# Cross attention in a decoder layer: a second, transposed score product with minus the maximum in its contraction, and normalisation after the values are weighed

## The chip, the cores and the metric

One core of one Trainium2 chip runs the whole program. The metric is the device time of one launch in microseconds (us). Engines are named as the profile does: PE (TensorE) multiplies matrices and reads its stationary operand by separate weight loads (PEld), ACT is ScalarE, DVE is VectorE, POOL is GpSimd, SP only issues DMAs here.

## The reference, cut to what matters

One decoder layer: x + attention, then x + cross attention, then x + mixture of experts, with a layer norm ahead of each. All is float32. The change is in the second part, which is, for B = 4 batches, 8 heads of 32 rows, and 256 queries m and 256 keys n:

```python
x = x + _L0_xattn_ref(_layernorm(x), ctx_2048, ctx_2048)     # x, ctx: (4, 256, 256)

qh = q.reshape(b * 8, 32, 256)          # 32 rows of the batch are one head's features
kh = k.reshape(b * 8, 32, 256)
vh = v.reshape(b * 8, 32, 256)
qk = einsum('bdm,bdn->bmn', qh, kh) / sqrt(32)
sm = softmax(qk, axis=-1)
ret = einsum('bmn,bcn->bcm', sm, vh)    # back to (4, 256, 256)
```

## The kernel before, in words

The layer is one program with a stream of instructions for each engine; semaphores alone order them. The stages follow each other: linear attention over four groups of heads (to about 283 us of the profile), cross attention (about 283 to 380 us), routing and the shared expert (to about 437 us), 64 experts (to about 632 us), the sum at the end.

**Scores.** Queries and keys are float32, and the product must be nearly as exact. So each operand is held as three blocks of 32 rows, stacked to a contraction of 96: ACT rounds a raw copy of 96 rows to the fast float32 type (`high_part`, L647 to L658), and one block is then overwritten by what the rounding left: the keys' by POOL (`low_keys`, L478), the queries' by DVE (`low_queries`, L911). The raw copies come by three DMAs each for a half batch (4 heads), `load_heads` (L366); the queries go out to memory first (`q_rows`, L374) and come back in this layout. There are two raw slots and two rounded slots, one for each half of a batch. One pair of heads is rounded at a time.

**One head** (`cross` of each engine) goes through this:

1. PE, `scores` (L1296): two products, queries as weights, into one of four PSUM banks: queries lie on partitions.
2. DVE: the maximum over the keys (L933), then times minus the scale into `nmx` (L937).
3. ACT: two exponentials of 256 keys (one for each half of the queries, since the bias is one value for each partition), which also add up the row sums (L676).
4. DVE inverts the sums (`invert_sums`, L917); POOL multiplies the exponentials with them (L489).
5. PE, `transpose_probs` (L1307): four 128x128 transposes, so that keys lie on partitions.
6. ACT for even steps and DVE for odd ones copy the result out of PSUM (`move_pT`, L660, L922).
7. PE, `weigh_values` (L1316): two float32 products with 32 columns of values as weights and 256 queries moving; the trace has two records for each float32 product. The result has the layout of x.
8. After four heads DVE adds it to x (`add_cross`, L905).

PE runs the transposes 3 heads (LAG) and the values 4 heads behind the scores; each engine's order is written out by hand, and batches 1 to 3 are a loop. Once for each batch PE transposes the values (`values`, L1286) and ACT copies them (L691). After six of the eight tiles of x are complete, DVE takes their norm statistics (L791, called at L963), ahead of the last copies of step 6. When all are complete come the last statistics, the normalisation and the transposes of the next stage.

```python
link(nc.vector.tensor_reduce(mx[:, h % PRING, :], ps[:, SB[h % 4], :]...., AX.X, ALU.max))
nc.vector.tensor_scalar(nmx[:, h % PRING, :], mx[:, h % PRING, :], -XSCALE, None, ALU.mult)
...
pool.tensor_tensor(p_s[:, i, :, :], p_s[:, i, :, :], inverse, ALU.mult).then_inc(s["p_normed"], 1)
```

The program as it stands, where the diff touches it:

Of the kernel before, what the change touches and what calls it, by code (L numbers as in the profile page):

```python
# [46 lines left out]
PRING = 8  # L47
# [47 lines left out]
def decoder_layer(nc, x_in, ctx_in, wq_in, wk_in, wv_in, wo_in, bo_in, gate_in, wgu_in, wd_in, sgu_in, sd_in, out):  # L95
    ctx = ExitStack()
    with ctx:
# [25 lines left out]
        bo_row = sb("bo_row", [1, D])  # L123

# [51 lines left out]
        def in_cross(name, shape, dt=F32):  # L176
# [6 lines left out]
        q_st = in_cross("q_st", [3 * XD, 2, XH // 2, D], F32R)  # L183
        k_st = in_cross("k_st", [3 * XD, 2, XH // 2, D], F32R)
        vT_s = in_cross("vT_s", [P, KT, D])
        p_s = in_cross("p_s", [P, PRING, 2, D])
        pT_s = in_cross("pT_s", [P, 2, 2, D])
        mx = in_cross("mx", [P, PRING, 2])
        nmx = in_cross("nmx", [P, PRING, 2])
        psm = in_cross("psm", [P, PRING, 2])  # L190
        prs = in_cross("prs", [P, PRING, 2])
# [55 lines left out]
            k_hi_ready q_hi_ready k_lo_ready q_lo_ready vT_made vT_moved  # L247
            s_made max_ready exp_done rcp_done p_normed t_made pT_moved av_made av_added
# [26 lines left out]
        SB = [0, 1, 2, 3]  # L275
        PT = 4
        AV = [5, 6]
        VT = 7
        TAB = [6, 7]

        LAG = 3
# [22 lines left out]
        def _(sp):  # L304
# [67 lines left out]
            for b in range(B):  # L372
                sp.wait_ge(s["xn_ready"], TILES + 2 * b + 2)
                sp.dma_start(q_rows[b * S:(b + 1) * S, :].rearrange("(a p) n -> p a n", p=P),  # L374
                             xn_s[:, 2 * b:2 * b + 2, :]).then_inc(q_stored[b], 16)
                if b == 0:
                    sp.wait_ge(s["attn_added"], GROUPS * B)
                    for half in range(2):
                        load_heads(k_raw, ctx_rows, 0, half, k_loaded)
                    sp.wait_ge(q_stored[0], 16)  # L380
                    for half in range(2):
                        load_heads(q_raw, q_rows, 0, half, q_loaded)
            for b in range(1, B):
                sp.wait_ge(q_stored[b], 16)
            with sp.Fori(1, B) as b:
                for half in range(2):

                    sp.wait_ge(s["k_lo_ready"], (b * 2 + half - 1) * 2)
                    load_heads(k_raw, ctx_rows, b, half, k_loaded)
                    sp.wait_ge(s["q_lo_ready"], (b * 2 + half - 1) * 2)  # L390
                    load_heads(q_raw, q_rows, b, half, q_loaded)
                    if half == 0:
                        load_context(b)
# [26 lines left out]
        def _(pool):  # L420
# [6 lines left out]
            pool.memset(eps_t[:, :], EPS).then_inc(s["consts"], 1)  # L427
            pool.memset(v_s[:, :, :, HEAD:HEAD + 1], 1.0).then_inc(s["consts"], 1)
# [49 lines left out]
            def low_keys(b, pair):  # L478
                pool.wait_ge(s["k_hi_ready"], b * 4 + pair + 1)
                half, heads = pair // 2, slice(pair % 2 * 2, pair % 2 * 2 + 2)  # L480
                pool.tensor_tensor(k_st[0:XD, half, heads, :], k_raw[0:XD, half, heads, :],  # L481
                                   k_st[0:XD, half, heads, :].bitcast(F32), ALU.subtract).then_inc(s["k_lo_ready"], 1)

            def cross(b, last=False):
                for h in range(XH):
                    pool.wait_ge(s["rcp_done"], b * XH + h + 1)
                    i = h % PRING
                    inverse = prs[:, i, :].rearrange("p (m a) -> p m a", a=1).broadcast_to([P, 2, D])
                    pool.tensor_tensor(p_s[:, i, :, :], p_s[:, i, :, :], inverse, ALU.mult).then_inc(s["p_normed"], 1)  # L489

                    if h == 0:
                        low_keys(b, 3)
                    elif h % 2 == 0 and not last:
                        low_keys(b + 1, h // 2 - 1)
            for pair in range(3):
                low_keys(0, pair)
            cross(0)
            with pool.Fori(1, B - 1) as b:
                cross(b)
            cross(B - 1, last=True)  # L500


# [67 lines left out]
        def _(act):  # L570
# [19 lines left out]
            act.wait_ge(s["consts"], 5)  # L590
# [56 lines left out]
            def high_part(st, raw, loaded, ready, b, pair):  # L647
                half, heads = pair // 2, slice(pair % 2 * 2, pair % 2 * 2 + 2)
                act.wait_ge(loaded[half], b * 48 + 48)

                at_least(act, s["s_made"], (b - 1) * XH + pair * 2 + 2)
                nc.scalar.copy(st[:, half, heads, :], raw[:, half, heads, :]).then_inc(s[ready], 1)  # L652

            def high_keys(b, pair):
                high_part(k_st, k_raw, k_loaded, "k_hi_ready", b, pair)

            def high_queries(b, pair):
                high_part(q_st, q_raw, q_loaded, "q_hi_ready", b, pair)  # L658

            def move_pT(n, h):  # L660
                act.wait_ge(s["t_made"], n + 1)

                at_least(act, s["av_made"], n - 1)
                nc.scalar.copy(pT_s[:, h % 2, :, :].rearrange("p a n -> p (a n)"), ps[:, PT, :]).then_inc(s["pT_moved"], 1)

            def cross(b, first=False, last=False):
                for h in range(XH):
                    n = b * XH + h

                    if (h - LAG) % 2 == 0 and (h >= LAG or not first):  # L670
                        move_pT(n - LAG, h - LAG)
                    act.wait_ge(s["max_ready"], n + 1)

                    at_least(act, s["t_made"], n - PRING + 1)
                    for m in range(2):
                        ins = nc.scalar.activation(p_s[:, h % PRING, m, :], ps[:, SB[h % 4], m * D:(m + 1) * D], ACT.Exp,  # L676
                                                   bias=nmx[:, h % PRING, m:m + 1], scale=XSCALE,
                                                   accum_out=psm[:, h % PRING, m:m + 1])
                    ins.then_inc(s["exp_done"], 1)

                    if h == 0:
                        high_queries(b, 3)
                    elif h % 2 == 1 and not last:
                        high_keys(b + 1, h // 2)
                    elif not last:
                        high_queries(b + 1, h // 2 - 1)
                    if h == LAG:
                        act.wait_ge(s["vT_made"], b + 1)

                        at_least(act, s["av_made"], b * XH)  # L690
                        nc.scalar.copy(vT_s[:, :, :], ps[:, VT, :].rearrange("p (k n) -> p k n", k=KT)).then_inc(s["vT_moved"], 1)  # L691
            act.wait_ge(s["attn_added"], GROUPS * B)
            for pair in range(4):
                high_keys(0, pair)
# [454 lines left out]
        def _(pe):  # L1149
# [190 lines left out]
            with pe.Fori(1, B) as b:  # L1340
                cross(b)
# [200 lines left out]
```

## Time and profile before

| | us |
|---|---|
| three runs | 667.52, 667.93, 668.73 |
| median | 667.93 |
| span of the profiled execution (its time is not listed apart from it) | 669.1 |
| cross attention in it, first key load issued to last addition to x | 284.2 to 380.2 |
| TensorE's mean granted clock, 1 is full speed | 0.942 |

| engine | busy us | share of the span |
|---|---|---|
| PE | 572.7 | 86% |
| PEld | 431.7 | 65% |
| DVE | 364.5 | 54% |
| ACT | 251.9 | 38% |
| POOL | 272.8 | 41% |

Busy times are sums over the whole program; a stage must be read by its own windows. A granted clock of 1.00 is 2.4 GHz and 0.50 is 1.2 GHz; values between are means over a stretch with both. An instruction's duration includes its latency, so in a dense row of instructions the spacing of their starts is what one costs. In the chain of waits each piece is followed back to what released it, and the pieces' lengths are such costs.

### The profile page before, as it was taken

What the parts mean: (1) busy time and instruction counts of PE and PEld (TensorE: products, weight loads), DVE (VectorE), ACT (ScalarE), POOL (GpSimd) and SP (SyncE); (2) the same over time, 40 slices, a digit from 0 to 9 for tenths busy, and PEclk for the clock granted to TensorE, in tenths of its full rate; (3) what the DMA queues carried; (4) which work ended last, traced back from release to release, by engine and by line L of the source; (5) the groups of instructions that cost most, each with busy time, mean ns of one, the idle gap of its engine ahead of it and who ended that gap; (6) DMA issues with size and microseconds to landing.
All of it is one profiled execution on the core that took longest, in us unless ns stands there. A gap on an engine that the chain in (4) does not pass through costs nothing.

```text
span 669.1 us, 11763 instructions
## 1 busy us (share of the span) xinstructions
PE 572.7 (86%) x3510; PEld 431.7 (65%) x3510; DVE 364.5 (54%) x956; ACT 251.9 (38%) x633; POOL 272.8 (41%) x246
## 2 busy tenths in 40 slices
PE   2999999999999999628878688969999999999640
PEld 2888888888888888624445356747666666666430
DVE  5223313330333133567888559856767766676178
ACT  2532342234224322167676343314444343443300
POOL 2780121021102100047776115556777776767400
PEclk9999999999999999957999799979999999999855
DMA  8289220002000000083310010017888788886183
GB/s 281 64 327 316 79 67 31 30 18 77 0 0 0 0 0 0 0 228 102 103 54 1 0 64 0 1 51 227 260 245 249 248 255 243 243 257 208 53 322 121
DMA packets 43570, 80.77 MB, mean 121 GB/s; under 512 B 5899, under 2 KB 19445, under 8 KB 43541
## 3 DMA queue, kind: packets, MB, share of 16 engines
q1 hardware_dynamic: 37397, 68.34, 32.3%
q0 software_dynamic: 6144, 12.08, 6.2%
q8 instruction: 14, 0.23, 0.1%
q14 instruction: 15, 0.12, 0.1%
HBM read 65.18 MB, written 15.73 MB: 121 GB/s over the span
## 4 chain that ended last, share of the span: by engine, by line
PE 63%; DVE 18%; issue 7%; ACT 4%; DMA 3%; SPq 2%; POOL 1%; DVEq 1%; POOLq 0%; ACTq 0%
PE ps L1172 24%; PE ps L1439 8%; PE ps L1459 5%; PE ps L1203 4%; PE ps L1216 4%; PE ps L1420 4%; DVE ohs L1061 4%; PE ps L1326 3%; DVE ysum L1144 3%; DVE aT_lo L860 2%; PE ps L1225 2%; PE ps L1379 2%; ACT aT_hi L600 2%; PE ps L1313 1%; DVE mx L933 1%
## 5 line engine op out<-in xcount | busy, mean ns | idle before, releaser
L434 POOL TENSOR_TENSOR w_lo<-w_raw,w_hi 128x1024 fp32r<-128x1024 f32 x16 | 38.0, 2382 | 170.8 <-ACT w_hi L588 170.8
L1439 PE MATMUL ps<-wgu_s,xeT 128*96 128x352 f32 x256 | 90.6, 477 | 0.4 <-DVE xeT L1087 0.4
L541 POOL DMA_INDIRECT xe<-h_rows,src_now x64 | 68.5, 1070 | 40.3 <-DVE dst_f L1079 28.8
L549 POOL DMA_INDIRECT y_rows<-oe,dst_now x64 | 65.6, 1026 | 23.4 <-issue 16.8
L1459 PE MATMUL ps<-wd_s,heT 96*96 96x256 f32 x256 | 65.8, 380 | 0.0
L1061 DVE TENSOR_TENSOR ohs<-slot_of,iota_c 128x768 bf16<-128x768 bf16 x65 | 61.9, 952 | 0.0
L1172 PE MATMUL ps<-w_hi,xT_hi 128*128 128x512 f32 x128 | 53.6, 419 | 0.0
L837 DVE COPY kv_s<-ps 64x260 f32<-64x260 f32 x32 | 13.6, 426 | 67.4 <-PE ps L1203 67.2
L1172 PE MATMUL ps<-w_hi,xT_lo 128*128 128x512 f32 x128 | 50.3, 393 | 0.0
L1172 PE MATMUL ps<-w_lo,xT_hi 128*128 128x512 f32 x128 | 50.0, 391 | 0.0
L1439 PEld LDWEIGHTS ps<-wgu_s,xeT 128*96 128x96 f32 x256 | 37.8, 166 | 18.7 <-issue 1.7
L746 ACT ACTIVATE he_a<-ps 96x176 f32<-96x176 f32 x64 | 20.0, 313 | 76.6 <-PE ps L1439 76.6
L616 ACT ACTIVATE k_s<-ps 128x512 f32<-128x512 f32 x32 | 19.1, 598 | 77.7 <-PE ps L1172 77.7
L489 POOL TENSOR_TENSOR p_s<-p_s,prs 128x512 f32<-128x512 f32 x32 | 38.7, 1209 | 23.6 <-DVE prs L920 23.6
L860 DVE TENSOR_TENSOR aT_lo<-ps,aT_hi 128x512 fp32r<-128x512 f32 x32 | 22.1, 692 | 45.7 <-ACT aT_hi L600 45.7
L481 POOL TENSOR_TENSOR k_st<-k_raw,k_st 32x512 fp32r<-32x512 f32 x16 | 20.9, 1313 | 59.8 <-ACT k_st L652 59.8
L1420 PEld LDWEIGHTS ps<-vals_now,ohs 128*96 128x96 bf16 x512 | 30.9, 126 | 21.2 <-DVE ohs L1061 16.1
L1459 PEld LDWEIGHTS ps<-wd_s,heT 96*96 96x96 f32 x256 | 36.7, 163 | 7.0 <-issue 0.3
L1326 PE MATMUL ps<-pT_s,vT_s 128*32 128x256 f32 x128 | 36.2, 418 | 3.7 <-ACT vT_s L691 3.7
L1420 PE MATMUL ps<-vals_now,ohs 128*96 128x96 bf16 x512 | 34.5, 212 | 5.1 <-DVE ohs L1061 4.0
L1172 PE MATMUL ps<-w_hi,aT_hi 128*128 128x256 f32 x128 | 38.2, 299 | 0.0
L611 ACT ACTIVATE qT<-ps 128x512 f32<-128x512 f32 x32 | 19.2, 599 | 49.5 <-PE ps L1172 49.5
(177 smaller groups left out, 1319.5 us busy)
## 6 DMA issues: line engine op xcount, KB each, us to landing
wgu_s<-in_wgu SPq DMA_DIRECT2D x64, 352.0 KB, 4.1
wd_s<-in_wd SPq DMA_DIRECT2D x64, 176.0 KB
y_rows<-zeros SPq DMA_DIRECT2D x16, 384.0 KB, 5.9
y_t<-y_rows SPq DMA_DIRECT2D x8, 768.0 KB, 4.7
k_raw<-in_ctx SPq DMA_DIRECT2D x24, 128.0 KB, 2.4
q_raw<-q_rows SPq DMA_DIRECT2D x24, 128.0 KB, 2.7
w_raw<-in_wq SPq DMA_DIRECT2D x4, 512.0 KB, 5.6
w_raw<-in_wk SPq DMA_DIRECT2D x4, 512.0 KB, 3.9
```

What stands on the lines that cost most here:

```text
L434: pool.tensor_tensor(w_lo[:, part, :], w_raw[:, part, :], w_hi[:, part, :].bitcast(F32), ALU.subtract).then_inc(s["w_lo_ready"], 1)
L489: pool.tensor_tensor(p_s[:, i, :, :], p_s[:, i, :, :], inverse, ALU.mult).then_inc(s["p_normed"], 1)
L541: pool.indirect_dma_start(xe[:, i, :], None, h_rows, bass.IndirectOffsetOnAxis(ap=src_now[:, i:i + 1], axis=0), bounds_check=bound, oob_is ...
L549: pool.indirect_dma_start(y_rows, bass.IndirectOffsetOnAxis(ap=dst_now[:, i:i + 1], axis=0), oe[:, i, :], None, bounds_check=bound, oob_is ...
L860: nc.vector.tensor_tensor(aT_lo[:, :, cols], ps[:, AT, :].rearrange("p (a n) -> p a n", a=PAIRS), aT_hi[:, :, cols].bitcast(F32), ALU.subt ...
L1061: nc.vector.tensor_tensor(ohs[:, i % RING, :, :], slots.broadcast_to([P, TILES, CAP]), iota_c[:, :].rearrange("p (a n) -> p a n", a=1).bro ...
L1172: ins = pe.matmul(bank, lhsT, rhs, start=(n == 0), stop=(n == 3 * len(pairs) - 1))
L1203: ins = pe.matmul(ps[:, KV + p // 2, (p % 2) * D:(p % 2) * D + 2 * (HEAD + 1)], k_s[:, t, p * P:(p + 1) * P], v_s[:, t, 2 * p:2 * p + 2, : ...
L1326: ins = pe.matmul(ps[r, AV[h // 4], 0:D], vT_s[:, k, h * XD:(h + 1) * XD], pT_s[:, h % 2, k, :], start=(k == 0), stop=(k == 1))
L1420: ins = pe.matmul(ps[0:CAP, TAB[i // 2 % 2], q:q + CAP], ohs[:, i % RING, j, :], vals_now[:, i % (RING // 2), j, :], start=(j == 0), stop= ...
L1439: ins = pe.matmul(ps[0:CAP, i % 2, 0:2 * M], xeT[:, i % 2, k, :], wgu_s[:, i % RING, k * 2 * M:(k + 1) * 2 * M], start=(k == 0), stop=(k = ...
L1459: ins = pe.matmul(ps[0:CAP, 4 + i % 2, 0:D], heT[:, i % 2, k, :], wd_s[:, i % RING, k * D:(k + 1) * D], start=(k == 0), stop=(k == 1))
```

## The change

The maximum is still taken from the scores with queries on partitions. But the scores that the exponential reads are a second product with keys on partitions, whose contraction has 8 more rows: in the queries' operand minus the row maximum (one row for each of 4 heads and 2 halves, zero elsewhere), in the keys' operand ones. So the maximum is subtracted inside the product, one exponential of 512 elements is enough for a head, and its result is already in the layout that `weigh_values` wants as weights. The values get a 33rd column of ones, which yields the row sums; the division is done on the 8 results of a group of 4 heads at once, and two transposes bring them to the layout of x. Head numbers u run over all 32; a group g has 4 heads; PE, ACT and DVE go by steps of 2 heads, written out without a loop.

The core of the diff, first the tiles and banks:

```diff
+XG = 2 * B
+XP = 2 * XG
+XK = 3 * XD + XH
+XSLOTS = 4
+EARLY = 4
-        q_st = in_cross("q_st", [3 * XD, 2, XH // 2, D], F32R)
-        k_st = in_cross("k_st", [3 * XD, 2, XH // 2, D], F32R)
+        q_st = in_cross("q_st", [XK, XSLOTS, XH // 2, D], F32R)
+        k_st = in_cross("k_st", [XK, XSLOTS, XH // 2, D], F32R)
+        vT_s = in_cross("vT_s", [P, 2, KT, XH, XD + 1])
+        pT_s = in_cross("pT_s", [P, 4, 2, D])
-        SB = [0, 1, 2, 3]
-        PT = 4
-        AV = [5, 6]
-        VT = 7
+        SB = [0, 1]
+        ST = [2, 3]
+        AV = [4, 5]
+        OT = 6
+        MT = 7
```

SP, and POOL with its constants ahead of everything and its part of the stage:

```diff
+            for g in range(2, XG):
+                sp.wait_ge(s["k_lo_ready"], 2 * g - 2)
+                load_heads(k_raw, ctx_rows, g // 2, g % 2, k_loaded)
+                if 2 * g - 2 <= EARLY:
+                    sp.wait_ge(s["q_lo_early"], 2 * g - 2)
+                else:
+                    sp.wait_ge(s["q_lo_ready"], 2 * g - 2 - EARLY)
+                sp.wait_ge(q_stored[g // 2], 16)
+                load_heads(q_raw, q_rows, g // 2, g % 2, q_loaded)
+                if g % 2 == 0:
+                    load_context(g // 2)
...
+            link(pool.memset(minus_own[:, :, :], 0.0))
+            pool.affine_select(out=minus_own[:, :, :], in_=minus_own[:, :, :], compare_op=ALU.not_equal, fill=-1.0, base=0,
+                               pattern=[[-1, XH], [0, P]], channel_multiplier=1).then_inc(s["consts"], 1)
...
+            pool.wait_ge(s["attn_added"], GROUPS * B)
+            link(pool.memset(vT_s[:, :, :, :, XD:XD + 1], 1.0))
+            for q in range(XP):
+                if q < XSLOTS:
+                    pool.memset(k_st[3 * XD:XK, q, :, :].bitcast(F32), 1.0).then_inc(s["ones_ready"], 1)
+                low_half(k_st, k_raw, "k_hi_ready", "k_lo_ready", slice(0, XD), q)
+                if q >= EARLY:
+                    low_half(q_st, q_raw, "q_hi_ready", "q_lo_ready", slice(2 * XD, 3 * XD), q)
```

ACT:

```diff
+            def exponentials(u):
+                act.wait_ge(s["st_made"], u + 1)
+                at_least(act, s["av_made"], u - 3)
+                nc.scalar.activation(pT_s[:, u % 4, :, :].rearrange("p k n -> p (k n)"), ps[:, ST[u % 2], :], ACT.Exp,
+                                     scale=XSCALE).then_inc(s["exp_done"], 1)
+            for step in range(-5, XP):
+                if step >= 0:
+                    for u in (2 * step, 2 * step + 1):
+                        exponentials(u)
+                if step + 5 < XP:
+                    high_part(k_st, k_raw, k_loaded, "k_hi_ready", step + 5)
+                    high_part(q_st, q_raw, q_loaded, "q_hi_ready", step + 5)
+                if (step + 1) % 4 == 0 and 0 <= step + 1 < XP:
+                    move_values((step + 1) // 4)
```

DVE:

```diff
+            def row_max(u):
+                dve.wait_ge(s["s_made"], u + 1)
+                g, j = u // 4, u % 4
+                at_least(dve, s["mt_made"], g - 1)
+                nc.vector.tensor_reduce(mx[:, g % 2, j, :], ps[:, SB[u % 2], :].rearrange("p (a n) -> p a n", a=2),
+                                        AX.X, ALU.max).then_inc(s["max_ready"], 1)
+            def spread_max(g):
+                dve.wait_ge(s["mt_made"], g + 1)
+                at_least(dve, s["st_made"], 4 * (g - XSLOTS) + 4)
+                nc.vector.tensor_tensor(q_st[3 * XD:XK, g % XSLOTS, :, :].rearrange("r j (a n) -> r (j a) n", a=2),
+                                        ps[0:XH, MT, 0:P].rearrange("r (a n) -> r a n", a=1).broadcast_to([XH, XH, P]),
+                                        minus_own[:, :, :], ALU.mult).then_inc(s["neg_ready"], 1)
+            def normalise_heads(g):
+                dve.wait_ge(s["av_made"], 4 * g + 4)
...
+                link(nc.vector.reciprocal(inverse, av[:, :, XD:XD + 1]))
+                at_least(dve, s["ot_made"], g - 1)
+                nc.vector.tensor_tensor(o_s[:, g % 2, :, :].rearrange("p a (j c) -> p (a j) c", c=XD), av[:, :, 0:XD],
+                                        inverse.broadcast_to([P, XH, XD]), ALU.mult).then_inc(s["o_ready"], 1)
+            for step in range(-5, XP + 3):
+                if step + 5 < EARLY:
+                    low_queries(step + 5)
+                if step % 2 == 1 and 0 <= (step + 1) // 2 < XG:
+                    spread_max((step + 1) // 2)
+                if step % 2 == 0 and 0 <= (step - 4) // 2:
+                    add_cross((step - 4) // 2)
+                if 0 <= step + 3 < XP:
+                    for u in (2 * step + 6, 2 * step + 7):
+                        row_max(u)
+                if step % 2 == 1 and 0 <= (step - 3) // 2:
+                    normalise_heads((step - 3) // 2)
+                if step == XP - 2:
+                    dve.wait_ge(s["av_added"], TILES - TB)
+                    row_stats(done)
```

PE (`values` and `scores` stay as they are but for their banks and waits):

```diff
+            def turn_max(g):
+                pe.wait_ge(s["max_ready"], 4 * g + 4)
+                at_least(pe, s["neg_ready"], g)
+                pe.transpose(ps[0:XH, MT, 0:P], mx[:, g % 2, :, :]...., ident[:, :]).then_inc(s["mt_made"], 1)
+            def scores_below(u):
...
+                at_least(pe, s["exp_done"], u - 1)
+                for n in range(2):
+                    ins = pe.matmul(ps[:, ST[u % 2], n * D:(n + 1) * D], k_st[:, g % XSLOTS, j, n * P:(n + 1) * P],
+                                    q_st[:, g % XSLOTS, j, :], start=True, stop=True)
+            def weigh_values(u):
...
+                for m in range(2):
+                    at = (m * 4 + j) * (XD + 1)
+                    for n in range(2):
+                        ins = pe.matmul(ps[:, AV[g % 2], at:at + XD + 1], pT_s[:, u % 4, n, m * P:(m + 1) * P],
+                                        vT_s[:, b % 2, n, u % XH, :], start=(n == 0), stop=(n == 1))
+            def turn_heads(g, values_before):
+                pe.wait_ge(s["o_ready"], g + 1)
+                at_least(pe, s["av_added"], g)
+                pe.wait_ge(s["vT_moved"], values_before)
+                for m in range(2):
+                    ins = pe.transpose(ps[:, OT, m * P:(m + 1) * P], o_s[:, g % 2, m, :], ident[:, :])
+            for step in range(-3, XP + 2):
+                if 0 <= step < XP:
+                    for u in (2 * step, 2 * step + 1):
+                        scores_below(u)
+                if step + 3 < XP:
+                    for u in (2 * step + 6, 2 * step + 7):
+                        scores(u)
+                if 0 <= step - 1 < XP:
+                    for u in (2 * step - 2, 2 * step - 1):
+                        weigh_values(u)
+                if step % 2 == 0 and 0 <= (step + 2) // 2 < XG:
+                    turn_max((step + 2) // 2)
+                if (step + 2) % 4 == 0 and (step + 2) // 4 < B:
+                    values((step + 2) // 4, max(0, (step - 2) // 2))
+                if step % 2 == 1 and 0 <= (step - 3) // 2:
+                    turn_heads((step - 3) // 2, min(B, (step + 5) // 4))
```

## Rows read from the trace of the kernel before

**Rows 1.** Busy time by stretch: PE, PEld, DVE, ACT, POOL, PE's clock, DMA share, GB/s.

```profile
293.00:303.00 10.00, 4.67 (x18) 3.74 (x18) 8.48 (x17) 8.51 (x24) 6.10 (x5) 0.50 0.67 204
303.00:323.00 20.00, 17.80 (x84) 9.77 (x84) 15.37 (x33) 14.03 (x45) 13.96 (x12) 0.88 0.32 93
323.00:343.00 20.00, 15.86 (x84) 8.94 (x84) 17.18 (x37) 14.95 (x47) 15.61 (x14) 1.00 0.33 96
363.00:383.00 20.00, 14.78 (x66) 7.40 (x64) 11.26 (x38) 7.00 (x21) 5.20 (x5) 0.83 0.00 1
```

**Rows 2.** The chain of waits in the stage: start, length (us), what.

```profile
303.59 1.88 PE ps L1326 x4
...
363.44 0.43 PE ps L1303 x2
363.87 0.44 PE ps L1313 x4
364.31 0.98 PE ps L1326 x4
...
370.06 1.97 DVE stats L791 x6
...
379.82 0.43 DVE x_s L908
```

**Rows 3.** Waits between 303 and 363 us: total, times, longest (us).

```profile
POOL p_s L489 <- DVE prs L920: 14.8, 22, 2.1
ACT p_s L676 <- DVE nmx L937: 12.5, 10, 1.8
...
DVE mx L933 <- PE ps L1303: 9.3, 13, 2.2
```

**Rows 4.** DVE in order of time: start and length in us.

```profile
347.63 1.16 DVE L937 TENSOR_SCALAR nmx<-mx 128x2 f32<-128x2 f32 x1
```

**Rows 5.** POOL in order of time, the same moment.

```profile
347.50 1.26 POOL L481 TENSOR_TENSOR k_st<-k_raw,k_st 32x512 fp32r<-32x512 f32 x1
```

**Rows 6.** Groups of instructions, shapes apart, 285 to 383 us: busy us, mean ns | idle.

```profile
L676 ACT ACTIVATE p_s<-ps,nmx 128x256 f32<-128x256 f32 x64 | 29.8, 471 | 14.6 <-DVE nmx L937 13.9
...
L933 DVE TENSOR_REDUCE mx<-ps 128x2 f32<-128x512 f32 x32 | 21.9, 684 | 11.3 <-PE ps L1303 11.2
L481 POOL TENSOR_TENSOR k_st<-k_raw,k_st 32x512 fp32r<-32x512 f32 x16 | 20.9, 1313 | 59.8 <-ACT k_st L652 59.8
```

**Rows 7.** Operations like the added ones, each from its stage in order of time.

```profile
386.35 3.79 PE L1353 MATMUL ps<-gate_s,xnT 128*128 128x64 f32 x32 [0.67 <-ACT xnT L581]
...
23.12 2.28 DVE L824 TENSOR_TENSOR x_s<-x_s,ps 128x2048 f32<-128x2048 f32 x1
...
391.63 0.63 ACT L709 ACTIVATE sc<-lg 128x512 f32<-128x512 f32 x1 [4.02 <-DVE lg L987]
...
25.73 0.97 POOL L440 MEMSET sd_s<- 96x1024 f32 x1
```

**Rows 8.** The chain of waits in the stage before: dense float32 products.

```profile
48.12 1.79 PE ps L1203 x16
```

**Rows 9.** The start of the program, ACT and POOL in order of time.

```profile
5.27 1.28 ACT L575 ACT_TABLE_LOAD   x1 [5.27 <-DVE mv L794]
...
8.71 2.34 POOL L434 TENSOR_TENSOR w_lo<-w_raw,w_hi 128x1024 fp32r<-128x1024 f32 x1 [6.47 <-ACT w_hi L588]
```

**Rows 10.** The start of the stage in order of time: start, length (us).

```profile
291.58 1.14 ACT L652 CAST q_st<-q_raw 96x512 fp32r<-96x512 f32 x2 [0.51 <-DMA q_raw<-q_rows]
...
293.60 1.28 ACT L676 ACT_TABLE_LOAD   x1
...
295.26 0.47 ACT L676 ACTIVATE p_s<-ps,nmx 128x256 f32<-128x256 f32 x1 [0.38 <-DVE nmx L937]
295.30 1.30 SPq L370 DMA_DIRECT2D k_raw<-in_ctx  x3
...
298.60 0.62 ACT L652 CAST k_st<-k_raw 96x512 fp32r<-96x512 f32 x1 [0.90 <-DMA k_raw<-in_ctx]
...
300.44 0.62 ACT L652 CAST q_st<-q_raw 96x512 fp32r<-96x512 f32 x1
```

More of the change, by code:

```diff
@@ L475, in _, with low_half @@
                     split(g, part)
[L478 to L500, printed above, removed]
+            def low_half(st, raw, hi_ready, lo_ready, rows, q):
+                pool.wait_ge(s[hi_ready], q + 1)
+                g, heads = q // 2, slice(q % 2 * 2, q % 2 * 2 + 2)
+                pool.tensor_tensor(st[rows, g % XSLOTS, heads, :], raw[rows, g % 2, heads, :],
+                                   st[rows, g % XSLOTS, heads, :].bitcast(F32), ALU.subtract).then_inc(s[lo_ready], 1)
+            pool.wait_ge(s["attn_added"], GROUPS * B)
[6 more added lines that the diff above has]
+                    low_half(q_st, q_raw, "q_hi_ready", "q_lo_ready", slice(2 * XD, 3 * XD), q)
             def stage_tokens(j, i):
@@ L644, in _ @@
             root(4, range(TILES - TB, TILES))
[L647 to L691, printed above, removed]
@@ L692, in _, with high_part @@
-            act.wait_ge(s["attn_added"], GROUPS * B)
-            for pair in range(4):
-                high_keys(0, pair)
-            for pair in range(3):
-                high_queries(0, pair)
-            cross(0, first=True)
-            with act.Fori(1, B - 1) as b:
-                cross(b)
-            cross(B - 1, last=True)
-            for h in range(XH - LAG, XH):
-                if h % 2 == 0:
-                    move_pT((B - 1) * XH + h, h)
+            def high_part(st, raw, loaded, ready, q):
+                g, heads = q // 2, slice(q % 2 * 2, q % 2 * 2 + 2)
+                act.wait_ge(loaded[g % 2], g // 2 * 48 + 48)
+                at_least(act, s["st_made"], 2 * (q - 2 * XSLOTS) + 2)
+                nc.scalar.copy(st[0:3 * XD, g % XSLOTS, heads, :], raw[:, g % 2, heads, :]).then_inc(s[ready], 1)
@@ L950, in _ @@
-            before = chain.n
-            for pair in range(3):
-                low_queries(0, pair)
-            cross(0, first=True)
-            with dve.Fori(1, B - 1) as b:
-                chain.enter(b, 1, chain.n - before)
-                cross(b)
-            chain.leave(B - 2)
-            cross(B - 1, last=True)
-            invert_sums(B * XH - 1, XH - 1)
-            done, rest = range(TILES - TB), range(TILES - TB, TILES)
-            dve.wait_ge(s["av_added"], 2 * (B - 1))
-            row_stats(done)
@@ L964, in _, with add_cross, low_queries @@
[L964 to L966 removed]
+            def add_cross(g):
+                dve.wait_ge(s["ot_made"], g + 1)
+                xs = one(x_s, g)
+                nc.vector.tensor_tensor(xs, xs, ps[:, OT, 0:D], ALU.add).then_inc(s["av_added"], 1)
+            def low_queries(q):
+                dve.wait_ge(s["q_hi_ready"], q + 1)
+                r, g, heads = slice(2 * XD, 3 * XD), q // 2, slice(q % 2 * 2, q % 2 * 2 + 2)
+                nc.vector.tensor_tensor(q_st[r, g % XSLOTS, heads, :], q_raw[r, g % 2, heads, :],
+                                        q_st[r, g % XSLOTS, heads, :].bitcast(F32), ALU.subtract).then_inc(s["q_lo_early"], 1)
@@ L967, in _ @@
             for b in range(B):
                 dve.wait_ge(q_stored[b], 16)
-            for half in range(2):
-                add_cross(B - 1, half)
             dve.wait_ge(s["av_added"], 2 * B)
@@ L1330, in cross @@
-            def cross(b, first=False):
-                values(b)
-                for h in range(XH):
-                    n = b * XH + h
-                    scores(b, n, h)
-                    if h >= LAG or not first:
-                        transpose_probs(n - LAG, (h - LAG) % XH)
-                    if h >= LAG + 1 or not first:
-                        weigh_values(b if h >= LAG + 1 else b - 1, n - LAG - 1, (h - LAG - 1) % XH, h < LAG + 1)
-            cross(0, first=True)
-            with pe.Fori(1, B) as b:
-                cross(b)
```

148 lines of the change are left out of this document (49 added, 99 removed).

## The prediction, written before the changed kernel was run

> **What bounds the kernel now.** I read the busy time by stretch first. Between 323 and 343 us, one batch of the steady state, PE is busy 15.9 of 20 us, DVE 17.2, ACT 15.0, POOL 15.6, at full clock [rows 1]: four engines near 80%, none full. So the stage is bound by a ring of handovers, not by one engine. The chain of waits shows what a head costs when nothing is late: 0.43 + 0.44 + 0.98 = 1.85 us [rows 2], all PE. With an eighth of the values' transposes (4 x 0.11 = 0.44 us, 0.06) that is 1.91, 61 us for 32 heads. But from the first weighing of values (303.59) to the last addition to x (380.25) [rows 2] 76.7 us pass, 2.40 a head. The waits name the half microsecond: POOL waits for the inverted sums, ACT for the negated maximum, DVE for scores [rows 3]. One handover is bad by itself: the negation of 256 numbers takes 1.16 us [rows 4], because POOL's subtraction began 0.12 us ahead of it [rows 5] and both end together. Last, the tail: the statistics (1.97 us at 370.06) stand ahead of a copy of the last heads, which then go one by one, partly at half clock, until 379.8 [rows 1, 2]. Heads in the steady state and this tail are what the change can win.
>
> **PE after the change.** Removed per head: 4 transposes and the values' product of 4 records (0.98). Added: 2 products of scores, and 8 records with 128 columns of weights and 33 columns moving. What does such a record cost? 64 columns moving: 3.79 / 32 = 0.118 us; 130 columns: 1.79 / 16 = 0.112 us [rows 7, 8]. Doubling the moving columns costs nothing, so the load of 128 weights paces both, and I take 0.112 for 33 columns too, with 0.118 as the upper bound and 0 as the lower. By the Trainium skill ("TensorE: Matmul & The Clock Gate", section "Back-to-back issue gap") an isolated product of up to 64 columns follows the last after some 25 ns; the 8 would then cost 0.2 instead of 0.9 us. The 64-column row speaks for 0.9.
>
> All 12 records of a head (4 of the two score products, 8 of the values) load 128 columns: 12 x 0.112 = 1.34 us. Switching between kinds: before, 6 such records and 0.98 make 1.65 of the measured 1.85 [rows 2], so 0.20 a head. Together 1.54; if the score products each cost the 0.43 of the chain, 0.43 + 0.43 + 0.95 = 1.81. For each group of 4 heads come the turn of the maximum (0.11), two of the results (0.22), half of the values' four (0.22) and three switches (0.2): 0.75. PE's work on a group is 4 x 1.54 + 0.75 = **6.9 us**, at most 8.0. PE hardly gains work (7.6 before): the gain is the waits.
>
> **DVE.** Per group four maxima at 0.68 [rows 6], the spreading of the maximum, one inverse, one multiplication and one addition of 256 (0.43 each, as the addition to x [rows 2]). Spreading has 8 x 128 elements in each of 8 partitions: a like one with 2048 takes 2.28 [rows 7], one with 256 takes 0.43, so 1024 take 1.22. Sum 2.7 + 1.2 + 0.15 + 0.43 + 0.43 = 4.95, below PE. But DVE's order makes a ring in odd steps: turn of the maximum, spreading 1.2, two maxima 1.4, inverse and product 0.75 with their waits, turn of the results 0.3: 3.75 with handovers. An even step is PE's own, 2 x 1.54 + 0.2, and 0.5 for the values every other time: 3.4. So 7.1 by the ring against 6.9 by PE; they mesh imperfectly, and I take **7.3 us a group**, 1.83 a head against 2.40, with 6.9 and 8.0 as ends.
>
> **ACT and POOL.** Per step of two heads ACT has two exponentials of 512 at 0.63 [rows 7] and two roundings at 0.62 [rows 10]: 2.5 of 3.65 us, where it now spends per head 2 x 0.47 [rows 6] on exponentials alone. POOL loses the normalisation and gains the queries' subtraction: 2 x 1.26 [rows 5] = 2.5 of 3.65. Both covered; if the step shrank below 2.5 they would be the bound.
>
> **DMAs.** Two raw slots remain. From the rounding of a group's last pair to that of the group two later: rounding 0.6, keys' subtraction 1.26, queries' 1.26, the loads 3.3 until keys land and 1.9 more for queries [rows 10], 8.3 us in all. The program gives it three steps, 11 us: 2.6 us of cover.
>
> **The start** pays. (1) Keys and queries are now rounded in turn, so the second pair of keys waits for the first queries (291.58) and is rounded at 292.1, not 288; POOL subtracts it until 294.0, and the load of group 2 goes out then, 1.3 us earlier than now (295.30; SP no longer waits for all q stores). It lands at 297.3 and 299.2. (2) But ACT's order has both roundings of that group, and the values' copy, ahead of the first exponential, then its table load of 1.28, which now is hidden at 293.60: first exponential at about 301.6, against 295.26 [rows 10]. (3) Beside it, DVE's three subtractions, two maxima, one subtraction, two maxima, turn and spreading end at 300.3. PE's first lower scores start then; the next turn waits for two maxima more, so step 1 starts at 303.8; at half clock (0.50 until 303 [rows 1]) it lasts to 308.3. POOL's four extra memsets of the ones rows (0.97 each [rows 7]) lie in its idle time there.
>
> **The end.** Steps 2 to 12: five pairs at 7.3 and 3.3: 39.8, to 348.1. Steps 13 to 15 have no upper scores: 2 x (1.54 - 0.3) = 2.5, with two turns 8.4 in all: 356.5. The statistics (1.97) come in step 14, where DVE has no maxima any more. Then 1.95 for the last two heads, inverse, product, turn and addition 1.75: **360.2**, against 380.25. What follows is unchanged and moves along.
>
> **Ahead of everything** POOL writes a mask of 8 x 1024: a memset of 0.97 [rows 7], a select that I bound by 0.3 and 1.2. POOL is idle 6.47 us there, since 2.24; ACT waits for the constants, and they'd be ready by 4.5, ahead of 5.27 [rows 9]. Cost 0, at worst 0.5.
>
> **Sum.** 669.1 - 20.0 = 649.1 for the profiled execution. Its span is 1.2 above the runs' median, so 647.9, say **648**.
>
> **Rivals.**
> - **The fill and the ring cost more.** Against the forecast, a group takes 8.0 (score products at the chain's 0.43): 5.5 x 0.7 = 3.9 us more; two further steps at half clock add 2.7 each. 652 to 657. For it: four engines with short cross-waits rarely mesh. 24%.
> - **DVE is held by POOL.** POOL runs 2.5 of each 3.65 us, and [rows 4, 5] show a DVE operation held until POOL's ends. If the spreading and the product of results were held too, by half of 1.26 each, a group costs up to 1.3 more, 8 x 1.3 = 10: 658. Against it: the maximum, which reads PSUM, has a mean of 0.684 though POOL is busy 75% of the time [rows 1, 6], and both added operations have one input in PSUM. 6%. The Trainium skill ("SBUF — State Buffer", section "Who interferes with whom") says that only a DVE operation with two SBUF inputs or in a two-port mode contends with GpSimd; by it only the subtractions at the start do, where it would cost some 1.3 us once.
> - **Slower: PE's clock stays at half.** The clock is 0.50 while PE is busy 4.7 of 10 us, and again in the tail [rows 1]. If the start's waits, or the turn of the maximum in every other step, kept it there, records cost 0.22: 12 x 0.22 + 0.2 = 2.85 a head, about 12.5 a group, 5.2 more than forecast. Four groups at half clock eat the gain; all eight give about 687. Against it: at PE busy 79% the clock stays 1.00 [rows 1], and I expect over 90%. With other mechanisms as heavy: 5%.
> - **Faster than forecast**: records of 33 columns near 0.03. PE's head is then under 1 us and DVE's ring binds at 3.75 + 3.0: 6.75 a group, 3 us less, and less at the end: 643. 10%.
>
> **How the numbers follow.** Forecast 55%, 643 to 653. A measurement of this kernel can tell about 0.2%, 1.3 us, from no change. Faster needs over 1.3 of the 20 us to survive: all cases but half clock, 93%. Same 2%, slower 5%. The range 641 to 657 takes in the fast rival and most of the first; left out are half clock, the held DVE and the far end of the first.
>
> **What would show it.** Right: first exponential about 6 us later than now; then PE over 90% busy at clock 1.00; starts of the 33-column records 0.11 apart; a period of 7.3 us for each spreading of the maximum; a spreading of 1.2; POOL and ACT with idle time before each instruction; no DVE operation over its usual length except the first subtractions; last addition near 360. Wrong: records below 0.1 or over 0.15; PE idle in odd steps by over 0.5 us for the results' normalisation; ACT waiting for loads after the start; a clock of 0.5 beyond 310 us.

## The result and the profile after

The changed kernel takes 678.85 us (median of 4 runs, 673.87 to 683.57) against 668.26 (667.52 to 668.73): a ratio of 1.0167, 95% interval 1.0101 to 1.0233. It is slower; whether by as much as 2% stays open, as the interval holds 2%. Its runs lie 10 us apart where those of before lie 1.2 apart, in two pairs: 673.87 and 674.79 us with a mean granted clock of 0.895 and 0.892, 682.90 and 683.57 us with 0.880 and 0.878. Ratios here and below leave out runs more than 1.5% above the fastest of the same kernel, which are one of run 10 and two of run 6. The profiled execution is one of the faster pair: it took 674.79 us with a span of 673.0, and the mean granted clock is 0.892 where it was 0.942. The 40 slices of the page of the changed kernel already say what happened: in slices 19 to 22, cross attention, PE is at 9 of 10 and its clock at 5 or 6, where before they had 7, 9, 9 and 9.

```profile
PE   2999999999999999549999798969999999999640
PEclk9999999999999999956655569979999999999955
```

The same stretches as in [rows 1], for the changed kernel (columns: PE, PEld, DVE, ACT, POOL, PE's clock, DMA share, GB/s):

```profile
305.00:310.00 5.00, 5.00 (x25) 5.00 (x25) 1.29 (x2) 2.29 (x5) 2.66 (x3) 0.50 0.39 118
...
315.00:320.00 5.00, 5.00 (x46) 5.00 (x45) 3.16 (x7) 3.45 (x7) 3.37 (x3) 0.95 0.64 186
320.00:325.00 5.00, 4.46 (x41) 4.35 (x39) 4.05 (x7) 3.16 (x7) 4.25 (x4) 1.00 0.48 143
325.00:330.00 5.00, 5.00 (x29) 5.00 (x29) 2.76 (x5) 2.73 (x7) 2.55 (x3) 0.57 0.19 64
...
345.00:350.00 5.00, 5.00 (x26) 5.00 (x26) 2.18 (x3) 1.46 (x3) 2.51 (x2) 0.50 0.00 0
```

PE is busy 5.00 of 5.00 us at half clock. It is not waiting for anybody; the other three engines, near 80% before [rows 1], are at 30 to 50%. Only from about 315.5 to 325.9 us is the clock full. At about 322.7 us PE waits 0.5 us for DVE, its only pause of that length between 305 and 375 us. The chain of waits of the changed kernel (start, length in us, what) has the prices at both levels:

```profile
317.72 0.48 PE ps L1263 x4
318.20 1.71 PE ps L1293 x16
...
322.74 0.43 DVE o_s L908
...
332.81 0.48 PE ps L1302 x2
333.29 0.85 PE ps L1280 x4
334.14 0.85 PE ps L1263 x4
334.99 3.25 PE ps L1293 x16
...
343.42 0.48 PE ps L1302 x2
...
378.72 0.43 DVE x_s L878
...
385.62 7.09 PE ps L1328 x32
```

L1280 is the lower score product, L1263 the upper, L1293 the values' product. The 16 records of two heads take 1.71 us at full clock and 3.25 at half: 0.107 and 0.203 each. A group of four heads lasts from 332.81 to 343.42, 10.6 us, and its last addition to x ends at 379.15, only 1.1 us ahead of the kernel before [rows 2]. What follows starts at half clock too: the router's 32 records take 7.09 us where they took 3.79 [rows 7]. From the last addition to the end the changed kernel takes 293.85 us and the kernel before 288.85: the router and the products next to it give back 5.0 us, and 5.0 - 1.1 is the 3.9 us by which the span grew.

The other added operations, in the groups of the changed kernel between 284 and 395 us (busy us, mean ns | idle before):

```profile
L1293 PEld LDWEIGHTS ps<-vT_s,pT_s 128*128 128x128 f32 x256 | 50.7, 302 | 0.0
L1293 PE MATMUL ps<-vT_s,pT_s 128*128 128x33 f32 x256 | 49.7, 366 | 0.0
...
L653 ACT ACTIVATE pT_s<-ps 128x512 f32<-128x512 f32 x32 | 17.4, 594 | 40.3 <-PE ps L1280 40.3
...
L897 DVE TENSOR_TENSOR q_st<-ps,minus_own 8x1024 fp32r<-8x1024 f32 x8 | 9.7, 1218 | 13.5 <-PE ps L1270 13.5
```

The weight loads fill the stage (50.7 us for this line alone), and ACT waits 40 us for PE.

### The profile page after: what moved, and what is told of

Its sections match the earlier page's. It is cut to its first block, busy times and chain, and to the rows that moved or that the text cites. A ratio compares the mean times of both kernels' runs of the same rounds, so it can differ in the third digit from the quotient of the medians.

```text
span 673.0 us, 11484 instructions
## 1 busy us (share of the span) xinstructions
PE 589.4 (88%) x3598; PEld 476.7 (71%) x3598; DVE 339.8 (50%) x888; ACT 229.0 (34%) x521; POOL 251.6 (37%) x233
## 4 chain that ended last, share of the span: by engine, by line
PE 69%; DVE 16%; issue 5%; ACT 3%; DMA 3%; POOL 1%; SPq 1%; DVEq 0%; POOLq 0%; ACTq 0%
PE ps L1130 23%; PE ps L1414 8%; PE ps L1293 7%; PE ps L1434 5%; PE ps L1161 4%; PE ps L1174 4%; PE ps L1395 4%; DVE ohs L1019 4%; DVE ysum L1102 3%; PE ps L1280 2%; DVE aT_lo L830 2%; PE ps L1183 2%; PE ps L1354 2%; ACT aT_hi L596 2%; PE ps L1339 1%
## 5 line engine op out<-in xcount | busy, mean ns | idle before, releaser
L1293 PEld LDWEIGHTS ps<-vT_s,pT_s 128*128 128x128 f32 x256 | 50.7, 302 | 0.0
L1293 PE MATMUL ps<-vT_s,pT_s 128*128 128x33 f32 x256 | 49.7, 366 | 0.0
L1174 PEld LDWEIGHTS ps<-kv_s,qT 128*128 128x128 f32 x256 | 32.3, 190 | 5.7 <-DVE a_s L822 4.0
L1045 DVE COPY xeT<-ps 128x192 f32<-128x192 f32 x64 | 22.7, 354 | 26.9 <-PE ps L1405 26.9
```

The source lines that it names most:

```text
L1174: ins = pe.matmul(ps[:, HO + p // 2, (p % 2) * w:(p % 2 + 1) * w], qT[:, p, (b * TB + t) * P:(b * TB + t + 1) * P], kv_s[:, p, :, :].rearr ...
L1293: ins = pe.matmul(ps[:, AV[g % 2], at:at + XD + 1], pT_s[:, u % 4, n, m * P:(m + 1) * P], vT_s[:, b % 2, n, u % XH, :], start=(n == 0), st ...
```

## The experiments

Two theories at the start. **A**: a stream that is bound by weight loads and moves few columns does not get the full clock, though PE never pauses. **B**: the short pauses of PE in odd steps (0.5 us at 322.7) let the clock fall.

**1 and 2: the same records with more columns moving.** The 33 columns are read two or four times by a repeating access; each product's copies land to its right, where the next overwrites them. The results stay the same, for which the bank is now ordered by head, then half.

```diff
-                    at = (m * 4 + j) * (XD + 1)
+                    at = (j * 2 + m) * (XD + 1)
...
-                        ins = pe.matmul(ps[:, AV[g % 2], at:at + XD + 1], pT_s[:, u % 4, n, m * P:(m + 1) * P],
-                                        vT_s[:, b % 2, n, u % XH, :], start=(n == 0), stop=(n == 1))
+                        ins = pe.matmul(ps[:, AV[g % 2], at:at + 4 * (XD + 1)], pT_s[:, u % 4, n, m * P:(m + 1) * P],
+                                        vT_s[:, b % 2, n, u % XH, :].rearrange("p (a c) -> p a c", a=1).broadcast_to([P, 4, XD + 1]),
+                                        start=(n == 0), stop=(n == 1))
```

> The changed kernel, but each values product moves its 33 columns twice (66 moving columns, the second copy lands where the next product overwrites it); the order of the results in the bank is by head, then half. Theory A (the clock falls although PE never pauses, because a stream bound by weight loads moves too few columns): a record keeps its 0.107 us at full clock and 0.203 at half, and the clock is full for a larger part of the stage than the 10 us of the changed kernel; anything between 645 and 675 us. Rival B (the clock falls because of PE's short pauses in odd steps, as at 322.7 us): no change, clock as in the changed kernel, 673 to 684 us.

> As the run with two copies, with four (132 moving columns), which a weight load of 0.107 us still covers. Theory A: full clock from about 308 us to the end of the stage, a group of four heads takes 6.3 us, last addition near 355 us, 645 to 651 us in all, faster than before. Rival B: the pauses are the same, so 673 to 684 us. Rival C (columns cost time in spite of the loads): record over 0.12 us and over 655 us at full clock.

Two copies: 655.26 us (650.82 to 659.94), ratio 0.9804 (0.9721 to 0.9886). Four copies: 647.18 us (646.17 to 648.76), ratio **0.9706** (0.9659 to 0.9754). Apart from the order of results in the bank, only the number of moving columns differs, and the ratio to the kernel before went from 1.0167 to 0.9706. The version with two copies has the new order too and lies between. With two copies the clock came up only at about 337 us in the profiled execution (659.26 us; two of the four runs took 651); with four, at 305. First the stretches with two copies, then with four:

```profile
330.00:335.00 5.00, 5.00 (x26) 5.00 (x26) 1.71 (x3) 2.10 (x4) 2.53 (x2) 0.50 0.00 0
335.00:340.00 5.00, 4.99 (x35) 4.87 (x34) 3.18 (x6) 2.58 (x5) 1.59 (x2) 0.78 0.49 137
```

```profile
300.00:305.00 5.00, 4.08 (x20) 3.79 (x20) 3.79 (x5) 4.23 (x9) 3.03 (x3) 0.51 0.78 218
305.00:310.00 5.00, 5.00 (x46) 4.97 (x45) 2.18 (x3) 2.54 (x6) 3.85 (x4) 1.00 0.38 114
...
345.00:350.00 5.00, 5.00 (x47) 5.00 (x46) 3.51 (x15) 3.57 (x6) 0.00 (x0) 1.00 0.02 5
```

The chain with four copies:

```profile
312.51 0.41 PE ps L1303 x2
...
313.87 1.80 PE ps L1293 x16
...
332.22 0.44 PE ps L1303 x2
...
352.36 0.43 DVE x_s L878
...
358.78 7.09 PE ps L1329 x32
```

The 16 records take 1.80 instead of 1.71 us with four times the columns; rival C (columns cost time) falls. Three groups go by from 312.51 to 332.22, 6.57 us each; the last addition ends at 352.8. The router's products behind it still run at half clock.

**3: half as many records.** Exponentials and values in the fast float32 type, so a product is one record of 34 columns; the low part of both is left out.

```diff
-        vT_s = in_cross("vT_s", [P, 2, KT, XH, XD + 1])
-        pT_s = in_cross("pT_s", [P, 4, 2, D])
+        vT_s = in_cross("vT_s", [P, 2, KT, XH, XD + 2], F32R)
+        pT_s = in_cross("pT_s", [P, 4, 2, D], F32R)
```

> The changed kernel with exponentials and values rounded to the fast float32 type, so that a values product of 34 columns is one record and not two: it leaves out the low part of both operands. Theory A: the stream is as light in columns for each record, the clock still falls; a step at half clock takes 0.85 + 0.85 + 1.65 + 0.35 = 3.7 us and not 5.4, the stage ends near 357 us and the next one starts at half clock: 653 to 660 us. Rival B: pauses of PE in odd steps become longer (ring of DVE 3.6 us against 2.0 of PE at full clock), so the clock falls at once or never rises: about the same time, but with PE idle at full clock ahead of each fall.

655.34 us (650.36 to 656.6), ratio 0.9831 (0.9785 to 0.9876). PE is dense and at half clock from 305 to beyond 350 us, as A had it, in the chain with 8 records instead of 16 (1.52 us). So it is not the number of weight loads alone that keeps the clock down. Nor is it simply how many columns pass in a us. A step of two heads has 8 records of 34 columns and 8 of 256 in 3.42 us here, and 16 of 66 and 8 of 256 in 5.12 to 5.23 us with two copies. That is more columns in each us here, and yet the clock rose at 337 us there and never in this stage, which lasts to 360 us in its profile. This version is faster than the kernel before although its stage runs at half clock throughout: 3.4 us a step.

```profile
303.83 1.52 PE ps L1293 x8
...
307.25 1.52 PE ps L1293 x8
```

```profile
350.00:355.00 5.00, 5.00 (x26) 5.00 (x25) 3.83 (x16) 1.79 (x4) 0.00 (x0) 0.50 0.00 0
```

**4: no pause.** The normalisation of a group goes ahead of the two maxima in DVE's odd steps.

```diff
+                if step % 2 == 1 and 0 <= (step - 3) // 2:
+                    normalise_heads((step - 3) // 2)
                 if 0 <= step + 3 < XP:
                     for u in (2 * step + 6, 2 * step + 7):
                         row_max(u)
-                if step % 2 == 1 and 0 <= (step - 3) // 2:
-                    normalise_heads((step - 3) // 2)
```

> The changed kernel with the normalisation of a group ahead of the two maxima in DVE's odd steps, so that PE has no pause there (0.5 us at 322.7 us in the changed kernel). Theory A: the clock falls all the same, since the stream is denser and no heavier: 671 to 684 us, and PE busy in every stretch at half clock. Rival B: without the pause the clock stays full once it has risen: near 650 us.

682.93 us (681.21 to 684.68), ratio 1.0229 (1.0180 to 1.0277): its four runs, 681.21 to 684.68 us with a mean clock of 0.878 to 0.883, lie where the slower pair of the changed kernel lies. PE does not pause for 80 us and stays at half clock all that time. So half clock needs no pause, and B falls as its cause. One part of B is not tested: in the changed kernel the clock fell at about 325.9 us, some 3 us after the pause at 322.7, and in this run there was no full clock that could have been lost.

```profile
305.00:310.00 5.00, 5.00 (x26) 5.00 (x25) 1.91 (x3) 2.08 (x5) 4.11 (x4) 0.50 0.64 185
...
380.00:385.00 5.00, 5.00 (x26) 5.00 (x25) 0.42 (x1) 2.27 (x4) 0.00 (x0) 0.50 0.00 2
```

**5, 6, 7, 8** ran on one chip. Run 5 has four copies and no pause. Run 6 is the changed kernel with each lower score product issued twice. Run 7 is run 5 with the router's 64 columns moving twice as well. Run 8 has four copies again.

```diff
-                for n in range(2):
+                for n in (0, 1, 0, 1):
                     ins = pe.matmul(ps[:, ST[u % 2], n * D:(n + 1) * D], k_st...
```

```diff
-                    ins = pe.matmul(ps[:, 4, j * E:(j + 1) * E], xnT[:, k, j * P:(j + 1) * P], gate_s[:, k, :],
-                                    start=(k == 0), stop=(k == KT - 1))
+                    r = 2 if j < TILES - 1 else 1
+                    ins = pe.matmul(ps[:, 4, j * E:(j + r) * E], xnT[:, k, j * P:(j + 1) * P],
+                                    gate_s[:, k, :].rearrange("p (a c) -> p a c", a=1).broadcast_to([P, r, E]),
+                                    start=(k == 0), stop=(k == KT - 1))
```

> Four copies of the 33 columns and the normalisation ahead of the maxima in DVE's odd steps, both at once. Theory A: the stream keeps its clock, and without the ring of DVE a group takes PE's own time, 2 x (0.48 + 0.48 + 1.80) + 0.11 + 0.44 + half of 0.44 = 6.3 us and not 6.6: 1 to 3 us below the run with four copies alone, 644 to 646 us. If the order of DVE were what let the clock fall in the run without the pause, it would fall here too: over 660 us.

> The changed kernel with 33 columns, in which every lower score product is issued twice to the same place: two more records of 256 moving columns a head, 0.22 us at full clock and 0.43 at half. Theory A, it is the columns of the whole stream that count and not those of one product: the clock holds, the stage has 7 us more of work than the run with four copies, 650 to 658 us, faster than the changed kernel although work was added. Rival: each record of 33 columns is what lets the clock go, or added work is just added work: clock as in the changed kernel and 32 x 0.43 = 14 us more on top of 679, near 690 us.

> As the run with four copies and no pause; besides, the router's products behind the stage (64 columns moving, 7.09 us for 32 records at half clock in the run with four copies, 3.8 in the kernel before) move their columns twice, for all but the last tile. Theory A: that stream raises the clock instead of holding it down, so the 32 records take between 3.8 and 7.1 us and the products behind them gain too: 0 to 4 us less. Rival: the rise comes at a time of its own, and nothing changes.

> The kernel with four copies once more, to stand beside the others on one chip: 646 to 649 us where the kernel before takes 665 to 669.

| | us, median (lowest to highest) | ratio (95%) |
|---|---|---|
| 5 | 645.79 (644.96 to 646.95) | 0.9650 (0.9624 to 0.9677) |
| 6 | 650.62, 651.22, 668.14, 669.09; before 670.09 | none |
| 7 | 645.05 (642.74 to 646.19) | 0.9636 (0.9610 to 0.9663) |
| 8 | 647.11 (646.61 to 647.55) | 0.9667 (0.9638 to 0.9696) |

Run 5: without the pause four copies gain 1.3 us more (645.79 against 647.11), not much over the spread; DVE's order, which in run 4 saved nothing, here saves a little. Run 6 is the strangest: 64 more products a launch, and all four runs are faster than any of the changed kernel. Two of them take what A expected (mean clock 0.943), two stay at 668 and 669 (0.916 and 0.914); no profile shows those two. So added columns in another product can bring the full clock too, without the new order in the bank, but not as surely. Its chain at full clock, with the lower scores at 0.96 instead of 0.48:

```profile
313.58 0.96 PE ps L1280 x8
314.54 0.48 PE ps L1263 x4
315.01 1.71 PE ps L1293 x16
```

The records with 33 columns cost 1.71 as ever. Run 7 is inconclusive: its 0.7 us over run 5 lie within the spread, and the router's 32 records took 3.80 in the profiles of both.

**9 to 12: where are the copies needed?** All without the pause; four copies only for heads 0 to 15 (9, and 12 again), 16 to 31 (10), 0 to 7 (11).

```diff
+                    at, r = (j * 2 + m) * (XD + 1), 4 if u < XH * B // 2 else 1
```

> The kernel with four copies and no pause, but only heads 0 to 15 move their columns four times; heads 16 to 31 move 33. Theory A: full clock from about 306 us until some us after head 16 is weighed (near 332 us), then half clock to the end of the stage though PE stays busy: a values group of 16 records takes 1.8 us before and 3.25 after. 660 to 670 us. Rival D (the clock follows its history, so that a stage that once has it keeps it, and one that lacks it never gets it): full clock to the end, 645 us.

> The mirror: 33 columns for heads 0 to 15, four copies for 16 to 31. Theory A: half clock as in the run without the pause (3.25 us for 16 records), until some us after head 16 is weighed, near 350 us there, then full clock (1.8): 660 to 668 us. Rival D: half clock throughout, 680 to 685 us.

> No pause, and four copies for heads 0 to 7 only. Theory A as it was put (33 columns drop the clock soon): full clock from 306 to about 325 us, then half, 668 to 676 us. Theory E, from the run with the first half (at half clock a stream of 33 columns rarely raises the clock, at full clock it mostly keeps it, as it then moves its columns at twice the rate): the clock is up by 307 us and stays for most of the stage in most runs: median 644 to 652 us, with single runs above, within 3 us of four copies everywhere.

> Heads 0 to 15 with four copies once more, for a second profile. Three of four runs took 644 us, and the profiled one, 649 us, had its clock fall at 348 us. Theory E: 643 to 650 us again; where a run is at 644, its profile shows full clock from 307 us to the last addition. Theory A: a fall within 10 us of head 16.

| | us, median (lowest to highest) | ratio (95%) |
|---|---|---|
| 9, first half | 644.46 (643.74 to 649.25) | 0.9657 (0.9608 to 0.9707) |
| 12, the same | 648.08 (645.28 to 648.97) | 0.9693 (0.9662 to 0.9725) |
| 11, first quarter | 648.10 (643.16 to 650.55) | 0.9697 (0.9663 to 0.9730) |
| 10, second half | 659.86 (651.10 to 665.53) | 0.9829 (0.9752 to 0.9905) |

Runs 9 and 10 ran on one chip, 11 and 12 on another. A as I first put it is wrong here: 33 columns did not bring the clock down at once. With the first half or only the first quarter copied, all three profiles have full clock from about 307 to 348 us, long after the last copy. It fell some 8 us after the upper scores were over (the last at about 340 us), when the stream was lower scores and 33 columns only; that this is the reason was not tested. First the stretches of run 12, then its chain:

```profile
305.00:310.00 5.00, 5.00 (x36) 5.00 (x36) 1.70 (x3) 2.67 (x5) 3.04 (x4) 0.78 0.55 153
...
340.00:345.00 5.00, 5.00 (x48) 5.00 (x47) 3.60 (x8) 1.95 (x5) 0.00 (x0) 1.00 0.02 5
345.00:350.00 5.00, 5.00 (x40) 5.00 (x39) 3.08 (x15) 3.11 (x5) 0.00 (x0) 0.81 0.01 2
350.00:355.00 5.00, 3.21 (x14) 2.68 (x14) 1.49 (x5) 0.00 (x0) 0.00 (x0) 0.50 0.00 0
```

```profile
346.82 1.97 PE ps L1293 x16
349.27 3.27 PE ps L1293 x16
```

Theory E (rarely raised from half, mostly kept at full) gave the medians of 11 and 12; it was drawn from run 9. Run 10 started at half clock and rose at about 338 us in its profile, some 6 us ahead of the first copy (the values' records of head 16 begin at 343.6), so its rise is not the copies' work; they may only have kept it:

```profile
320.00:325.00 5.00, 5.00 (x26) 5.00 (x26) 1.54 (x3) 2.10 (x4) 2.52 (x2) 0.50 0.17 52
...
335.00:340.00 5.00, 5.00 (x35) 5.00 (x34) 3.21 (x6) 2.58 (x5) 1.62 (x2) 0.71 0.45 147
```

Rival D (never gained once lacked) falls with that. Run 10 also settles the order of the results in the bank: up to head 16 it has the new order and 33 columns, and was at half clock until 338 us, where run 5, with the same order of instructions and four copies, was at full clock from about 306.

## Why the prediction was wrong

I forecast 648 us, with a range of 641 to 657; it is 678.85. The step that failed is the one against the slower rival: "at PE busy 79% the clock stays 1.00 [rows 1], and I expect over 90%". PE was busy over 90%, and the clock was at half for most of the stage, so that 16 records took 3.25 us and not 1.71, and a group 10.6 to 11.5 us where I had 7.3. The sign that I had named for it, "a clock of 0.5 beyond 310 us", appeared. I had given half clock 5%, for pauses of PE, and had priced it at about 687 for all eight groups (8 x 5.2 above 648 is 689.6; the slip decides nothing). Price and side were near (678.85, and 682.93 where the whole stage is at half clock), the reason was not: the run without the pause is at half clock throughout. All other steps were argued at full clock, and the busy share was the one argument that they'd get it. Where the prediction says "Doubling the moving columns costs nothing, so the load of 128 weights paces both", I had the light stream in hand, and read it only as a price. The rows of before had no dense stream of 33 columns to show the clock of; the nearest, 64 columns [rows 7], lasts 3.8 us.

The rest, against the changed kernel and the run with four copies, which shows the steps at full clock:

- **A record of 33 columns, 0.112**: 0.107 at full clock, 0.203 at half. Right in price at full clock; the faster rival's 0.03 did not appear. The Trainium skill ("TensorE: Matmul & The Clock Gate", section "LDWEIGHTS (loading the stationary operand)") has the load's time go with the columns of weights; an estimate by its formula is 128 / 1.2 = 107 ns. The trace agrees with that at full clock, and not at half, where 203 ns were measured.
- **PE's head 1.54**: too high. A score product costs 0.24 a head and switching nothing that shows: 0.24 + 0.24 + 0.86 = 1.34 at full clock.
- **Group 7.3 us**: 6.57 with four copies, so the forecast was on the safe side. At half clock 10.6 to 11.5, where I had 12.5.
- **DVE's ring in odd steps**: it was there at full clock (the results' product ends at 323.2 and PE waits for it), and worth some 1.3 us in all, run 5 against run 8. Taking it away with 33 columns (run 4) gained nothing.
- **Spreading the maximum 1.2**: 1.218. **DVE held by POOL**: no; the spreading took 1217 to 1219 ns in all eight cases, the product of results 424 to 426.
- **The start**: first exponential at 300.19 where I had 301.6 and the kernel before 295.26 [rows 10]. It came 4.9 us later than before, where I had 6.3, and held PE at half clock as it did before.
- **Loads, ACT, POOL, the mask**: covered but for little; with four copies ACT waits 0.5 us for queries after 305 us, and PE waits 0.5 us in all for ACT's copies of the values. The mask took 0.94 + 1.08 us, its constants were ready by 4.4 us, ahead of 5.27 [rows 9].
- **The end, 360.2**: 379.15 in the changed kernel, 352.8 with four copies. The sum of the forecast came to 648 for the mechanism at full clock; the run with four copies took 647.18, partly by luck. The stage gave 7.4 us more than forecast, and what follows took 3.4 us longer than before, with the router at half clock. That leaves its span, 645.0, 4.1 below the 649.1 of the sum. The rest is that its median lies 2.2 above this span, where I had put the median 1.2 below.
- **Nothing behind the stage changes**: wrong. It moves along only if the clock is handed over; 5.0 us were lost there.
- The profiled execution's own time was put 1.2 above the median from its span. Spans here lie about 1.8 below the time of the same run (673.0 and 674.79), so that execution was nearer 671, some 3.0 above the median. The slip decides nothing, as it stands on both sides of the sum.

What stays open: what in the stream the chip goes by. Shown is that more columns in the same records, at nearly the same time for each, give the full clock early and in all runs (four copies: mean clock 0.938 to 0.945 in the eight runs of 2 and 8), and that fewer loads do not (run 3). Shown too is that after a start with copies the clock was kept through 33 columns while upper scores ran beside them (profiles of 9, 11 and 12). Those three runs lack DVE's pause; whether 33 columns keep the full clock through it was not tried, so the fall at 325.9 us in the changed kernel may be the pause's work or the stream's. Why it rose at 315.5 in the changed kernel, at about 337 and 338 in runs 1 and 10, and not at all in run 4, though the stream of run 4 is that of run 10 there but for the order in the bank, was not settled; nor why two runs of number 6 lost it.

## What to carry to other kernels

A dense PE is not a fast PE: before trusting a busy share, look at the granted clock of a stream of that shape, above all where few columns move for each load of weights. Turning an operand round so that 128 weights serve 33 columns cost half the clock in most of its stage and in the start of the next, though its price at full clock was right. Where such a product must stand, repeating its moving columns into space that is overwritten is worth a try: 132 columns took 1.80 us for 16 records where 33 took 1.71. With that and one reordering of DVE the ratio went from 1.0167 to 0.9650, 3.5% below the kernel before.

## What the runs showed of the hardware that was not expected

- PE at 5.00 of 5.00 us busy for 80 us at a granted clock of 0.50 (run 4), which no row of before suggested. The Trainium skill ("TensorE: Matmul & The Clock Gate", section "Why this matters for your kernels") advises to keep TensorE busy without a break to get the higher clock; by that advice run 4 should be the best version, and its median of 682.93 us is the highest of all. The measurement decides.
- The same 16 records: 1.71 us with 33 columns, 1.80 with 132, both at full clock; 3.25 with 33 and 3.31 with 66 at half.
- Adding 64 products of 256 columns to a launch made it faster, 650.62 to 669.09 against 673.87 to 683.57 us (medians of the kernel before beside them 670.09 and 668.26).
- Removing a pause of PE did not shorten the whole (682.93 against 678.85, with two of the latter's runs at 683), while the same edit with four copies took 1.3 us off, not much over the spread.
- A level once reached is kept by a stream that reaches it late or not at all by itself: full from 307 to 348 us with copies in the first 8 of 32 heads only (run 11), against a rise at about 338 us in run 10 and none in run 4.
